# Windowed attention with halo: the softmax division after the maxima of its step, and the values' evictions all on ScalarE

## What was changed

The division of windows 0 to 4 goes from the head of VectorE's steps 3, 5, 7, 9 and 11 to their ends, with a wait for the window before it. ScalarE evicts both halves of a bank of values, in two instructions of 64 partitions; VectorE only waits for them and passes its semaphore on.

```diff
                     if j < 3:
-                        nc.scalar.activation(vt[to:to + 64, 4 * j:4 * j + 4:2, :],
-                                             bank[0:64, :].rearrange("p (m c) -> p m c", m=2), ACT.Copy)\
-                            .then_inc(proj_hi, 1)
+                        for i in range(2):
+                            ins = nc.scalar.activation(vt[to:to + 64, 4 * j + i:4 * j + 4:2, :],
+                                                       bank[64 * i:64 * i + 64, :].rearrange("p (m c) -> p m c", m=2),
+                                                       ACT.Copy)
+                        ins.then_inc(proj_hi, 1)
...
-                    if j < 3:
-                        nc.vector.tensor_copy(vt[to:to + 64, 4 * j + 1:4 * j + 4:2, :],
-                                              bank[64:P, :].rearrange("p (m c) -> p m c", m=2)).then_inc(proj_lo, 1)
-                    else:
-                        dve.wait_ge(proj_hi, p + 1)
-                        dve.wait_ge(proj_lo, p)
-                        dve.sem_inc(proj_lo, 1)
+                    dve.wait_ge(proj_hi, p + 1)
+                    dve.wait_ge(proj_lo, p)
+                    dve.sem_inc(proj_lo, 1)
...
             def window(w, number, done, steps):
+                dve.wait_ge(win_done, number + HEAD)
+                dve.sem_inc(passed_dve, 1)
                 dve.wait_ge(pv_done, done)
...
                     for s in range(TILES):
-                        if s % 2 and s >= 3:
-                            w = (s - 3) // 2
-                            window(w, w0 + (WINDOWS * t + w), s0 + (STEPS * t + 2 * s), d0 + (WINDOWS * t + w))
                         for ahead, unit in units(s, False):
...
                             chunk_moments(n, c0 + 32 * (n + 1))
+                        if s % 2 and s >= 3:
+                            w = (s - 3) // 2
+                            window(w, w0 + (WINDOWS * t + w), s0 + (STEPS * t + 2 * s), d0 + (WINDOWS * t + w))
```

## The program it belongs to

```python
q = jnp.einsum('bchw,oc->bohw', x, q_weight)
...
kv = jnp.einsum('bchw,oc->bohw', x, kv_weight)
kv = jnp.pad(kv, ((0, 0), (0, 0), (HALO, HALO), (HALO, HALO)))
...
attn = jnp.einsum('bnqd,bnkd->bnqk', q, k) * SCALE
attn = attn + pos_embed_rel(q, height_rel, width_rel)
attn = jax.nn.softmax(attn, axis=-1)
out = jnp.einsum('bnqk,bnkd->bnqd', attn, v)
...
x = x + _L0_conv_ref(_gn(x), ...)
```

## Baseline

| | |
|---|---|
| time, median of 3 runs | 5836.42 us (5823.7 to 5857.12) |
| the profiled execution's own time | 5848.15 us |
| its span | 5846.6 us |
| TensorE matmuls busy | 4964.3 us (85%) |
| VectorE busy | 3721.5 us (64%) |
| ScalarE busy | 2260.0 us (39%) |
| GpSimd busy | 2347.0 us (40%) |
| mean granted TensorE clock | 0.964 |
| reciprocal of a window, mean of 576 | 1750 ns |
| one product of a window, mean of 1152 | 286 ns |
| one maximum (2 heads' pairs), mean of 2322 | 617 ns |
| VectorE's half of a values' eviction, mean of 318 | 694 ns |

### One profiled run, no edit

The page is one execution under the profiler, slowest core; times in us unless marked ns, Lnnn a source line. Parts: engine busy times, 40 slices in busy tenths (PEclk is TensorE's granted clock), DMA queues, the critical chain, the costliest instruction groups (busy, mean ns, idle before and its releaser), DMA issues.

```text
span 5846.6 us, 297388 instructions
## 1 busy us (share of the span) xinstructions
PE 4964.3 (85%) x125621; PEld 3481.8 (60%) x125621; DVE 3721.5 (64%) x6530; ACT 2260.0 (39%) x4730; POOL 2347.0 (40%) x2822
## 2 busy tenths in 40 slices
PE   3888888888888888888888888888888888888887
PEld 2665665656655666666566665666666666665555
DVE  3666656666666666666666666666666666666665
ACT  1433443334333343333433443433433333343333
POOL 4334343443334343434334343434343434344433
PEclk8999999999999999999999999999999999999999
DMA  6555455554555544555445555555454555455544
GB/s 206 158 151 172 132 162 153 164 156 143 159 155 165 149 152 143 169 154 162 144 150 167 159 158 152 157 149 169 147 165 139 171 155 157 142 165 158 168 136 149
DMA packets 438431, 915.04 MB, mean 157 GB/s; under 512 B 72538, under 2 KB 282402, under 8 KB 436802
## 3 DMA queue, kind: packets, MB, share of 16 engines
q1 hardware_dynamic: 336610, 587.43, 34.3%
q0 software_dynamic: 100448, 307.89, 17.2%
HBM read 573.87 MB, written 321.20 MB: 153 GB/s over the span
## 4 chain that ended last, share of the span: by engine, by line
PE 49%; DVE 15%; issue 13%; DMA 13%; SPq 4%; POOL 3%; ACT 2%; DVEq 1%; POOLq 0%; ACTq 0%
PE pvb L719 12%; DVE rr L1021 8%; PE stb L701 6%; PE proj L611 6%; PE mxb L680 6%; PE proj L599 5%; PE proj L629 5%; PE proj L581 4%; DMA k_mem<-knat 4%; PE stb L694 4%; DVE nm L1015 3%; DMA bl<-b_mem 3%; DMA qs<-q_mem 3%; DVE bst L947 2%; SPq L315 2%
## 5 line engine op out<-in xcount | busy, mean ns | idle before, releaser
L859 ACT ACTIVATE prob<-stb 128x512 f32<-128x512 f32 (+1 forms) x2496 | 1277.5, 562 | 2019.4 <-PE stb L701 2019.2
L1015 DVE TENSOR_REDUCE nm<-mxb 128x2 f32<-128x448 f32 x2322 | 1348.2, 617 | 618.1 <-PE mxb L680 617.1
L532 POOL TENSOR_TENSOR ostage<-osc,ostage 128x256 f32<-128x256 f32 x576 | 419.2, 731 | 1980.6 <-DVE osc L1025 1977.8
L719 PE MATMUL pvb<-prob,vt 128*32 128x64 f32 (+1 forms) x27648 | 1107.4, 245 | 80.0 <-issue 79.7
L719 PE MATMUL pvb<-prob,ones 128*32 128x64 f32 (+1 forms) x27648 | 1083.0, 240 | 78.1 <-issue 77.9
L1021 DVE RECIPROCAL rr<-pvb 128x256 f32<-128x256 f32 x576 | 1008.2, 1750 | 166.9 <-PE pvb L719 163.3
L680 PE MATMUL mxb<-ks,qs 128*64 128x256 f16 x9288 | 788.9, 282 | 343.3 <-DVE nm L1015 259.1
L719 PEld LDWEIGHTS pvb<-prob,vt 128*32 128x32 f32 x27648 | 702.4, 113 | 276.9 <-issue 255.3
L701 PE MATMUL stb<-qs,ks 128*64 128x128 f16 (+1 forms) x19968 | 790.8, 222 | 58.5 <-issue 58.2
L719 PEld LDWEIGHTS pvb<-prob,ones 128*32 128x32 f32 x27648 | 748.1, 112 | 88.7 <-issue 87.5
L701 PEld LDWEIGHTS stb<-qs,ks 128*64 128x64 f16 x19968 | 586.7, 112 | 338.6 <-issue 316.1
(11 more groups left out here) (63 smaller groups left out, 4288.3 us busy)
## 6 DMA issues: line engine op xcount, KB each, us to landing
ks<-k_mem SPq DMA_DIRECT2D x588, 208.0 KB, 3.6
qs<-q_mem SPq DMA_DIRECT2D x582, 192.0 KB, 4.9
k_mem<-knat SPq DMA_DIRECT2D x196, 416.0 KB, 3.3
ostage<-in_x POOLq DMA_DIRECT2D x392, 192.0 KB
q_mem<-qnat SPq DMA_DIRECT2D x196, 384.0 KB, 2.7
b_mem<-qnat SPq DMA_DIRECT2D x194, 384.0 KB, 4.0
schunk<-in_x POOLq DMA_DIRECT2D x384, 192.0 KB
out_x<-ostage POOLq DMA_DIRECT2D x384, 192.0 KB, 5.2
```

The costliest lines, as they stand in the source:

```text
L719: mm = nc.tensor.matmul(o, v, prob[:, g, h].rearrange("p r q -> p (r q)")[:, c0:c0 + n], start=(blk == m and m % 2 == 0 and g == 0 and kin ...
L859: nc.scalar.activation(prob[:, g, :, r0:r0 + n, :], stb[g][:].rearrange("p (h r q) -> p h r q", h=GH, r=2)[:, :, r0:r0 + n, :], ACT.Exp).t ...
L1015: nc.vector.tensor_reduce(nm[:, m // 6, 2 * g:2 * g + 2, m % 6], windows, axis=AX.XY, op=ALU.max, negate=True).then_inc(max_done, 1)
```

## Timing with the edit

Change in run time: -1.1%.

The changed kernel took 5772.11 us (median of 4 runs, 5768.11 to 5777.33) against 5837.82 us for the kernel before (4 runs): ratio 0.9892, 95% interval 0.9862 to 0.9921, so 1.1% faster. The prediction was 5865 us with 5800 to 5925.

The account below looks back on a forecast made before the run. The prediction took TensorE, busy for 85% of the span, to bound the kernel. Stops removed and added, plus the later division at the row's end, came to some 0.3 us more per row, 30 us: 5865 us, range 5800 to 5925.

Parts of the forecast that it names:

- the four places: Stops expected to go in steps 7 and 9 (0.85, 1.70 us) and to come in steps 6 and 10 (0.9, 1.5 us).
- 0.85 us in step 7: TensorE's stop where VectorE divides a window ahead of step 7's maxima; the move should remove it.
- 1.70 us in step 9: TensorE's stop where VectorE divides a window ahead of step 9's maxima; the move should remove it.
- 0.9 us in step 6: New TensorE stop: step 5's moved division stands ahead of the next maxima, first ending at about 3032.7, wanted at 3031.84.
- 1.5 us in step 10: New TensorE wait: step 10's value products reuse the window's bank, whose division ends near 3050.1; TensorE arrives at 3048.66.
- The way to a faster time: Shorter step 10 stop: most of 2.55 us stays gained, less 0.9 us, about 5720 us; over 0.5% faster had chance 0.22.
- a gain of 0.15 us: Rows with statistics: 0.85 + 1.70 - 0.9 - 1.5 us, the sum of the four stops.
- a loss of 0.7 us: Last four rows of an image, without statistics: step 9 frees only about 0.85 us, so a loss near 0.7 us.
- the loss at the row's end: VectorE waits for both serial ScalarE evictions, so the last division starts about 0.45 us later, ahead of maxima TensorE already awaits.
- 0.3 us per row: All terms together: some 0.3 us more time in each block row, 30 us in all.

## Review

### Why the prediction was wrong

**The main cause.** The forecast was 5865 us, slower than the kernel before; measured were 5772.11 us, 1.1% faster. The change gains this because VectorE no longer divides a window ahead of the maxima in steps 7 and 9, where TensorE stood waiting 0.71 and 1.41 us per block row, while the stops that this opens in steps 6 and 10 are shorter (0.22 and 1.32 us): 0.58 us less per row, 56 us in all. The division's move alone took the kernel to 0.9909 of its time (0.9877 to 0.9940), and without the move in step 11 to 0.9907 (0.9891 to 0.9924). Neither move did it alone: with step 7 alone moved the ratio was 0.9976 (0.9951 to 1.0001), with step 9 alone 0.9992 (0.9974 to 1.0009), and with all moved but step 9 the kernel was slower, 1.0025 (1.0013 to 1.0037). Every kernel that gained 1% also had the moves of steps 3 and 5, which no run tried apart; the one in step 5 opens the stop of step 6, and in steps 3 to 5 together the idle time hardly changed (1.78 to 1.69 us per row).

**Right: the four places.** The prediction had the stops of 0.85 us in step 7 and 1.70 us in step 9 go, and stops of 0.9 us in step 6 and 1.5 us in step 10 come in their place, the second because the value products of step 10 reuse the bank of the window that is then being divided. In the one row that was read for it, the traces show 0.85 and 1.70 us gone, 0.72 and 1.29 us new. The way to a faster time that it named, a short stop in step 10, is not what happened: that stop measured 1.32 us per row.

**Wrong: one row stood for 96.** In eight of an image's twelve block rows VectorE also takes statistics of the next image. The sum of the four stops in the one row that was read, a gain of 0.15 us, was carried to all of these rows, and for the other four a loss of 0.7 us was reckoned. This is the step that failed, above all its term of 0.9 us for the new stop in step 6. The row was the first of an image, where nothing else holds TensorE ahead of step 6's third maximum and the stop measured 0.72 us. In 53 of 96 rows it is held there by other waits first, mostly loads of biases, and the new stop is 0.0 us; the mean of all rows is 0.22 us. Where a gain of 0.15 us or a loss of 0.7 us was forecast, the four stops measured 0.48 + 1.69 - 0.21 - 1.29 = 0.67 us gained in the rows with statistics and 1.16 + 0.86 - 0.24 - 1.38 = 0.40 us in those without. In the rows without statistics other waits took that up: TensorE's idle time of a whole such row is 7.11 us after and 7.07 us before, so no loss of 0.7 us, but no gain either. Their steps 6 to 10 took 0.56 us less all the same: the same matmuls took 0.59 us less, and the time at the lower clock in these steps fell from 72 to 17 us over the 32 rows. In one of these rows of each image step 7 alone had stopped 1.9 to 4.1 us.

**Wrong: the loss at the row's end.** The values' evictions in series were to start the row's last division 0.45 us later; of the 0.3 us per row that the forecast added in all, some 0.17 us is left for this by its own sums. The last division does start 0.71 us later (4.77 us after step 12's first matmul, 4.06 us before). The forecast left out that the moved division of step 11 delays it too: moved alone, it does so by 0.92 us, and the evictions alone by 0.65 us. Step 1 does stop 0.70 us longer, but step 2 stops 0.89 us less: its waits for the queries' load (37.0 us in all before, 4.3 us after) and its pauses of the instruction stream pass while TensorE already stands still. A delay ahead of other waits is not lost time until those have run out.

**The values' evictions.** They were expected to cost some at the row's end. Alone they made the kernel 1.32% slower (ratio 1.0132, 1.0099 to 1.0165), and little of it by stops: by the same estimate 13 us more idle time and 62 us more work, at a clock of 0.954 in the profile, with half-speed stretches in steps 9 and 10 in 32 rows instead of 8. On top of the moved division they change nothing that can be told: 0.9892 (0.9862 to 0.9921) with them, 0.9909 (0.9877 to 0.9940) without.

**What stays open.** Half-speed stretches in steps 9 and 10 come in all seven profiles that keep the stop of step 9 (20 to 116 us in all) and in none of the four in which its division is moved and step 10 stops instead. In steps 1 to 3 they sum to 102 to 142 us where step 1 stops 0.58 to 0.67 us per row, and to 123 to 222 us where it stops 1.12 to 1.52 us. Why they come in some rows and not in others was not settled; no run set the stops apart from what stands around them. With step 7 alone moved the ten runs fell into two clusters, four near 5773 us and six of 5796 to 5828 us, which differ mostly in the clock; why is open too.

### What to carry to other kernels

Before a stop seen in one iteration is multiplied by their number, count it over all of them: the same place can be held by another wait in most, and then a new wait there is free. Price a stop of TensorE by its length and by the granted clock of the stretch behind it. Compare idle times of one chip with each other, over several runs. Moves that each show nothing can pay together, so test them with one left out as well as one at a time.

### What the runs showed of the hardware

- A kernel can lose all of a saving in waits to the clock: with the division moved in all steps but 9 TensorE stood still some 42 us less than before (an estimate from the spans and clocks of ten runs and of 19 of the kernel before on the same chip), and the kernel was 0.25% slower, since the mean clock of those runs was 0.957 against 0.968.
- A stop of 1.86 us in step 9 was followed by a stretch at a clock of 0.58, where eight matmuls that take 0.60 us took 1.07 us; a stop of 1.29 us in step 10 was followed by full clock.
- TensorE's `issue` waits here are pauses of the instruction stream. In the block rows of all eleven profiles each one over 0.4 us (194 to 255 of them in a profile) ends 0.9 to 1.9 us after a 16 KB packet of the instruction queue has ended, while such packets come only every 5.6 us in the mean (1034 in 5.8 ms).
- These pauses are not a fixed cost: the products' `issue` waits were 157.6 us before, 125.9 us after and 101.5 us with step 11 alone moved, with the same matmuls.
